# Down product with two of four chunks of h as two fp32r parts, and one addition of squares on GpSimd

## The diff under test

The transposed down weights are stored as fp32r. Of the four chunks of h, chunks 0 and 1 are split into a high part (h rounded to fp32r) and a low part (the rest, also fp32r): ScalarE rounds chunk 0, VectorE rounds chunk 1 and forms both low parts. The parts lie in the buffers `qm` of the attention stage. The down product takes chunks 2 and 3 in fp32, and chunks 0 and 1 as four fp32r products. VectorE's first addition of squares moves to the end of the same round, the second goes to GpSimd, except that of the last group. ScalarE squares before it rounds the next x.

```diff
-        wdT = sb("wdT", [P, FC, P])
+        wdT = sb("wdT", [P, FC, P], F32R)
...
+        h_parts = [buf[:, :, :, :, :].rearrange("p u a j s -> p (u a j s)").rearrange("p (k c n) -> p k c n", k=2, c=2)
+                   for buf in qm]
...
+            def sum_pairs(g):
+
+                pool.wait_ge(f_sqp, g + 1)
+                need(pool, f_ss, g)
+                pool.tensor_tensor(sq_sum[:, :], sq_pair[:, 0, :], sq_pair[:, 1, :], ALU.add).then_inc(f_sqs, 1)
+
             def ffn_step(i, parity):
                 if exists(i - 2):
                     ffn_root(i - 2)
+                if exists(i - 1) and not (isinstance(i, int) and i == GROUPS):
+                    sum_pairs(i - 1)
...
+            def round_chunk(g, parity):
+                act.wait_ge(f_gelu, g * 2 + 1)
+                act.copy(h_parts[parity][:, 0, 0, :], h[parity][:, 0, :]).then_inc(f_hi0, 1)
+
...
                 if exists(i):
                     gelu(i, parity)
+                    round_chunk(i, parity)
+                    squares(i, parity)
                 if exists(i + 2) and not (isinstance(i, int) and i == 0):
                     ffn_hi(i + 2, parity)
-                if exists(i):
-                    squares(i, parity)
...
-            def square_sum(g):
+            def split_chunks(g, parity):
+
+                parts = h_parts[parity]
+                dve.wait_ge(f_gelu, g * 2 + 1)
+                dve.tensor_copy(parts[:, 0, 1, :], h[parity][:, 1, :]).then_inc(f_hi1, 1)
+                dve.wait_ge(f_hi1, g + 1)
+                dve.tensor_tensor(parts[:, 1, 1, :], h[parity][:, 1, :], parts[:, 0, 1, :].bitcast(F32), ALU.subtract)
+                dve.wait_ge(f_hi0, g + 1)
+                dve.tensor_tensor(parts[:, 1, 0, :], h[parity][:, 0, :], parts[:, 0, 0, :].bitcast(F32), ALU.subtract).then_inc(f_lo, 1)
+
+            def add_squares(g):
                 dve.wait_ge(f_sq, g + 1)
-                need(dve, f_ss, g)
+                need(dve, f_sqs, g)
                 dve.tensor_tensor(sq_pair[:, :, :], sq[:, 0:2, :], sq[:, 2:4, :], ALU.add).then_inc(f_sqp, 1)
-                dve.wait_ge(f_sqp, g + 1)
-                dve.tensor_tensor(sq_sum[:, :], sq_pair[:, 0, :], sq_pair[:, 1, :], ALU.add).then_inc(f_sqs, 1)
+                if isinstance(g, int) and g == GROUPS - 1:
+                    dve.wait_ge(f_ss, g)
+                    dve.wait_ge(f_sqp, g + 1)
+                    dve.tensor_tensor(sq_sum[:, :], sq_pair[:, 0, :], sq_pair[:, 1, :], ALU.add).then_inc(f_sqs, 1)
...
             def ffn_step(i, parity):
-                if isinstance(i, int) and i == GROUPS:
-                    square_sum(i - 1)
                 if exists(i - 2) and not (isinstance(i, int) and i == GROUPS + 1):
                     mean_square(i - 2)
-                if exists(i - 1) and not (isinstance(i, int) and i == GROUPS):
-                    square_sum(i - 1)
+                if exists(i):
+                    split_chunks(i, parity)
                 if exists(i - 2):
                     scale(i - 2, parity)
                     if isinstance(i, int) and i == GROUPS:
                         mean_square(i - 1)
                     finish(i - 2, parity)
+                if exists(i):
+                    add_squares(i)
...
             def ffn_down(g, parity):
                 pe.wait_ge(f_gelu, g * 2 + 2)
+                pe.wait_ge(f_lo, g + 1)
...
-                    for c in range(FC):
-                        last = pe.matmul(dst, h[parity][:, c, P * t:P * t + P], wdT[:, c, :], start=c == 0, stop=c == FC - 1)
+                    for c in (2, 3):
+                        pe.matmul(dst, h[parity][:, c, P * t:P * t + P], wdT[:, c, :].bitcast(F32), start=c == 2, stop=False)
+                    for k in range(2):
+                        for c in range(2):
+                            last = pe.matmul(dst, h_parts[parity][:, k, c, P * t:P * t + P], wdT[:, c, :],
+                                             start=False, stop=k == 1 and c == 1)
                     if late == GROUPS - 1 and t % 2 == 1:
                         last.then_inc(f_last, 1)
-                    if late is not None and t == (2, 1)[late - GROUPS + 2]:
+                    if late is not None and t == 2:
                         sum_squares(g)
```

More of the change, by code:

```diff
@@ L199, in program @@
         f_sq, f_sqs, f_down, f_ss, f_y = (sem(n) for n in ("f_sq", "f_sqs", "f_down", "f_ss", "f_y"))
+        f_hi0, f_hi1, f_lo = sem("f_hi0"), sem("f_hi1"), sem("f_lo")
         d_out = [sem(f"d_out{i}") for i in range(2)]
```

## The program it belongs to

```python
def _ternary_linear(x, w):
    alpha = jnp.mean(jnp.abs(w))
    w_t = jnp.sign(w) * (jnp.abs(w) > 0.5 * alpha).astype(w.dtype)
    w_q = w + jax.lax.stop_gradient(w_t - w)
    d = x.shape[-1]
    rms = jnp.sqrt(jnp.sum(x * x, axis=-1, keepdims=True)) / jnp.sqrt(jnp.asarray(d, x.dtype))
    x_norm = x / (rms + EPS)
    return jnp.einsum('bsd,fd->bsf', x_norm, w_q)
def _L0_ffn_ref(x, w_up, w_down):          # w_up: 512 x 128, w_down: 128 x 512
    h = jax.nn.gelu(_ternary_linear(x, w_up), approximate=False)
    return _ternary_linear(h, w_down)
x = x + jnp.tanh(g_xattn[0]) * attention(layernorm(x), ctx)
x = x + jnp.tanh(g_ffn[0]) * _L0_ffn_ref(_layernorm(x), w_up, w_down)
```

## The kernel as it stood

| | |
|---|---|
| time, median of 3 runs (lowest to highest) | 388.92 us (387.68 to 393.62) |
| profiled execution, its own time / its span | 391.03 us / 389.2 us |
| mean granted clock of TensorE | 0.977 |
| TensorE matmul busy | 366.2 us (94%) |
| TensorE weight load busy | 315.4 us (81%) |
| VectorE busy | 301.2 us (77%) |
| GpSimd busy | 228.1 us (59%) |
| ScalarE busy | 218.4 us (56%) |
| chain that ended last | PE 77%, DVE 12%, issue 4%, POOL 2%, DMA 2% |

### Profiler output for the unedited kernel

One profiled execution on the slowest core, in us unless ns is written; L12 is line 12 of the kernel. 1 busy time (PEld: TensorE's weight loads), 2 busy tenths in 40 slices (PEclk: granted clock), 3 DMA queues, 4 the chain that ended last, 5 costly groups with the idle time before them and its releaser, 6 DMA issues.

```text
span 389.2 us, 16955 instructions
## 1 busy us (share of the span) xinstructions
PE 366.2 (94%) x6676; PEld 315.4 (81%) x6676; DVE 301.2 (77%) x925; ACT 218.4 (56%) x358; POOL 228.1 (59%) x304
## 2 busy tenths in 40 slices
PE   7958999999999999999999999988797999999995
PEld 6846888888888888888888888766787898989895
DVE  6886799898898898988988988884256675657666
ACT  3315656566556646656565665553671757566670
POOL 5672465855856757658558653575383656566242
PEclk9979999999999999999999999999896999999999
DMA  6623232342242242232323120100001001010102
GB/s 168 162 78 81 73 99 60 89 105 56 74 114 54 67 114 49 79 85 67 90 63 79 37 57 18 43 3 2 2 1 56 27 29 54 27 54 27 56 27 83
DMA packets 56503, 24.42 MB, mean 63 GB/s; under 512 B 28752, under 2 KB 54288, under 8 KB 56464
## 3 DMA queue, kind: packets, MB, share of 16 engines
q1 hardware_dynamic: 55072, 23.41, 23.7%
q10 hardware_dynamic: 1392, 0.46, 0.6%
HBM read 11.27 MB, written 4.19 MB: 40 GB/s over the span
## 4 chain that ended last, share of the span: by engine, by line
PE 77%; DVE 12%; issue 4%; POOL 2%; DMA 2%; ACT 1%; DVEq 1%; SPq 0%; POOLq 0%; ACTq 0%
PE ps_o L953 16%; PE ps_o L1103 14%; PE ps_s L915 10%; PE ps_q L892 8%; PE ps_q L936 7%; PE ps_q L883 3%; PE ps_s L900 3%; DVE nmax L661 3%; PE ps_q L941 2%; PE ps_s L972 2%; PE ps_s L923 2%; PE ps_q L972 2%; PE ps_q L973 2%; PE ps_q L1117 2%; PE ps_s L973 2%
## 5 line engine op out<-in xcount | busy, mean ns | idle before, releaser
L470 ACT ACTIVATE prob<-ps_q,exp_sb 128x512 f32<-128x512 f32 x128 | 92.5, 774 | 88.1 <-PE ps_q L941 79.9
L661 DVE TENSOR_REDUCE nmax<-ps_s 128x8 f32<-128x512 f32 x128 | 82.3, 685 | 8.2 <-PE ps_s L915 5.1
L953 PE MATMUL ps_o<-v_b,prob 128*64 128x54 f32 x2048 | 79.5, 226 | 0.0
L953 PEld LDWEIGHTS ps_o<-v_b,prob 128*64 128x64 f32 x2048 | 67.3, 137 | 12.8 <-issue 2.9
L1103 PE MATMUL ps_o<-wdT,h 128*128 128x128 f32 x480 | 61.7, 290 | 2.7 <-DVE ctx_in L839 2.7
L1103 PEld LDWEIGHTS ps_o<-wdT,h 128*128 128x128 f32 x480 | 59.1, 204 | 3.3 <-ACT h L522 2.7
L915 PE MATMUL ps_s<-km,qm 128*128 128x256 f32 x256 | 51.8, 319 | 5.4 <-DVE nmax L661 4.1
L915 PEld LDWEIGHTS ps_s<-km,qm 128*128 128x128 f32 x256 | 36.0, 190 | 20.0 <-DVE v_b L652 7.8
L346 POOL TENSOR_TENSOR X<-X,attn 128x256 f32 (+1 forms) x32 | 23.3, 728 | 47.2 <-DVE attn L685 46.8
L936 PE MATMUL ps_q<-qm,km 32*64 32x256 f32 x1024 | 43.1, 391 | 1.6 <-DVE w_nthr L715 0.8
L415 POOL TENSOR_TENSOR rt<-mean_sq,half_exp 128x4 f32<-128x4 f32 x16 | 27.9, 1747 | 22.3 <-DVE mean_sq L806 22.1
(11 more groups left out here) (138 smaller groups left out, 704.4 us busy)
## 6 DMA issues: line engine op xcount, KB each, us to landing
X<-in_x SPq DMA_DIRECT2D x16, 256.0 KB, 2.9
ctx_in<-in_ctx SPq DMA_DIRECT2D x16, 256.0 KB, 3.2
qm<-q SPq DMA_DIRECT2D x64, 64.0 KB, 2.1
km<-k SPq DMA_DIRECT2D x61, 64.0 KB, 2.0
out<-ctx_in SPq DMA_DIRECT2D x15, 256.0 KB, 2.3
mask_rep<-in_mask_BxS_ik SPq DMA_DIRECT2D x32, 64.0 KB, 3.1
wu_in<-in_L_ffn_w_up SPq DMA_DIRECT2D x1, 256.0 KB, 5.7
wd_in<-in_L_ffn_w_down SPq DMA_DIRECT2D x1, 256.0 KB, 6.8
```

Source lines behind the costliest of these rows:

```text
L470: act.activation(prob[:, b].rearrange("p n s -> p (n s)"), ps_q[:, 512 * b:512 * b + 512], ACT.Exp, scale=cols[:, 0:1], bias=cols[:, 1:2]) ...
L661: dve.tensor_reduce(nmax[:, :, :, a], ps_s[:, 512 * (a % 2):512 * (a % 2) + 512].rearrange("p (h b s) -> p h b s", h=2, b=UB), AX.X, ALU.m ...
L953: last = pe.matmul(ps_o[64 * b:64 * b + 64, 512 * pair + 64 * n:512 * pair + 64 * n + VW], prob[:, pair * 2 + b, n, :], v_b[parity][:, at: ...
```

## On the chip

New time over old: 1.0087, so slower.

| | before | changed |
|---|---|---|
| median of 20 runs (lowest to highest) | 389.15 us (387.64 to 393.69) | 392.23 us (391.45 to 395.47) |
| ratio of changed to before, 95% interval | | 1.0087 (1.0064 to 1.0111) |
| profiled execution, span / mean granted clock | 389.2 us / 0.977 | 390.6 us / 0.983 |

The change made the kernel 0.9% slower. That is small, but clear of the noise, and the time lies just outside the range that was given.

What follows compares the result with a forecast made beforehand. TensorE was taken to bound the kernel where the change acts. From 388.9 us, about 1 us of gain in the products and 0 to 1 us added for first and last groups gave 388.0 us, range 380 to 392.

Steps and rivals of the forecast that it cites:

- TensorE's work: Feed-forward down product: 16 fp32r products 110 to 118 ns apart, gaining 0 to 0.13 us a group, 0 to 2 us in all.
- the 118 ns of the forecast: Down product before the change: 32 passes in 3.77 us, taken as 118 ns each.
- Both strong alternatives: Down product: load hides, 378.5 us (faster, 0.18), or fp32r streams at a quarter rate, 413 us (slower, 0.09).
- a hidden load: Down product: 16 products take about 65 ns, a group loses 0.85 us, kernel 378.5 us; chance of faster 0.18.
- a quarter-rate fp32r product: Down product: narrow fp32r product streams at 213 ns, adding 1.5 us a group, kernel 413 us; chance of slower 0.09.
- The split on VectorE: Feed-forward round: VectorE gains a copy and two subtractions, gives away a 0.69 us addition, at most +1.4 us.
- The added work stays in the slack: Feed-forward round: VectorE reaches 5.7 us, ScalarE about 4.8, GpSimd 5.2, within TensorE's 6.64 us.
- All stay below 6.6: Feed-forward round: VectorE, ScalarE and GpSimd each stay busy for less than 6.6 us, so TensorE still bounds.
- The last groups: First and last groups of the feed-forward stage: less slack there, so 1 us more was allowed.

## Looking back

### Why the prediction was wrong

The change splits two of the four chunks of h into two fp32r parts each and moves the second addition of squares from VectorE to GpSimd. The forecast was no change, 388.0 us with a range of 380 to 392. Measured were 392.23 us, 0.87% more than before. A round below is the work on one group of 512 tokens in the feed-forward stage.

- TensorE's work, right. The forecast took 16 fp32r products as no faster than the 16 fp32 passes that they replace, because the load of 128 weight columns stays, and gave a gain of 0 to 0.13 us a group. With the addition back on VectorE, where TensorE sets the round again, a down product took 3.72 us in place of 3.77, and the rounds 6.69 in place of 6.65. Within a down product, fp32 passes and fp32r products both average 112 ns from one to the next; the 118 ns of the forecast hold a longer first tile. The Trainium skill, "TensorE: Matmul & The Clock Gate", section "LDWEIGHTS (loading the stationary operand)", gives the time of a weight load as the columns divided by 1.2, in nanoseconds, which is 107 for 128; the distance from one instruction to the next is a little above that here, 112 ns, so the spacing agrees roughly with that figure, while the duration that the trace records for the load itself, 192 ns, does not.
- Both strong alternatives, given small chances: a hidden load would have made the down product some 0.85 us shorter, a quarter-rate fp32r product 1.5 us longer, and neither shows: it got 0.05 us shorter.
- The split on VectorE, mis-sized to the safe side: a copy and two subtractions less one addition were put at most at +1.4 us and measured 0.42 + 0.69 + 0.68 - 0.69 = +1.1.
- The step that failed: "The added work stays in the slack", with 5.7 us a round for VectorE, 5.2 for GpSimd, and "All stay below 6.6", TensorE's round. The busy times of VectorE and GpSimd were added up from durations that each has beside the old schedule. The new addition on GpSimd starts when the root ends, 0.4 us before VectorE starts the factor of the group. Two of its instructions with four columns then waited for GpSimd's long ones: the addition that writes `rt_eps` took 1.24 us in place of 0.16 and the product that writes `rs` 0.87 in place of 0.16, 1.8 us a round. GpSimd's addition itself took 1.62 us, where 1.04 were forecast. VectorE was busy for 6.75 us of a round instead of 4.35, became the engine that sets the round, and the round went from 6.65 to 7.13 us. Eight such rounds are 3.8 us.
- The last groups, allowed 1 us with the first ones, took 0.7 us more from group 14 on in the profile (13.75 in place of 13.0). About 0.3 of it comes with the changed order: it takes 13.3 us with neither split nor addition on GpSimd, and 13.2 to 13.3 with only one of the two. The other 0.45 appears only in the three kernels that have both there (13.7 to 13.8), as in the loop.

The main cause is thus the sum of two parts, each harmless to the round alone: VectorE's own new work (1.1 us a round) and the collision with GpSimd's addition (1.8 us a round, of durations that overlap in part). Together they took the round from 6.65 to 7.13 us. Shown by the runs: with the addition on GpSimd and no split, `rt_eps` is as long (1.23 us), but the rounds are 6.65 us and the kernel takes 388.5 us, as before. With the split and the addition on VectorE, `rt_eps` is 0.15 us, the rounds are 6.69 us, and the kernel took 388.7 us in 12 executions (ratio 1.0011, 0.9969 to 1.0053), though 393.2 us in 4 earlier ones, whose mean granted clocks were 0.969 to 0.982. With the addition on VectorE only in the eight loop rounds and all else as changed, they are 6.69 us and the kernel takes 390.3 us, 1.4 more than the kernel before and still not told apart from it (ratio 1.0025, 0.9983 to 1.0068). With the same work, but GpSimd's addition ahead of the root, the rounds are 6.81 us; its time, 393.7 us in 4 executions, was not shorter.

The evidence for the rounds is firm: the figure of 6.69 us (53.45 to 53.49 us for eight) came in three profiles of two kernels, the one with the addition on VectorE twice. The evidence for the total is weaker, since the times of single executions scatter by 6 us even in the kernel before (387.6 to 393.7), and two kernels with shorter rounds took 393 us and more in 4 executions each. What the change could have brought in these rounds is also seen: nothing, as the down product hardly got shorter.

### What to carry to other kernels

Slack of VectorE and GpSimd can't be added up separately: an instruction of a few columns with two SBUF inputs took up to 1.1 us longer here, the rest of what GpSimd ran at that moment, so ask where in the round the moved instruction will start and what starts with it. Splitting an fp32 product into two fp32r products gained nothing with 128 moving columns, where two passes became two products of the same spacing of 112 ns; a longer moving operand was not tried. And compare kernels by rounds at full clock in the trace, as well as by medians, where a stretch at half clock comes and goes.

### What the runs showed that was not expected

- The collision is not only with two-input instructions. With GpSimd's addition ahead of the root, VectorE's cast of 512 elements, with one SBUF input, went from 0.42 to 0.96 us on average.
- It goes both ways, and a part of it was in the kernel before: its root on GpSimd took 1.90 us on average beside VectorE's 1.23 us addition, and 1.09 in the changed kernel, where that addition had moved. GpSimd's normalising product (`xn`) took 1.04 us in the changed kernel and 1.84 in the one without the split, with VectorE's first addition beside it at 1.70 in place of 1.22.
- The granted clock in the first rounds of the stage differs between executions of one kernel: with the addition on VectorE its mean was 0.66 from 295 to 300 us in one profile and 1.00 in the other. For the kernel with the addition on VectorE, executions at a mean clock of 0.989 took 387.0 us and at 0.973 392.5 us, a larger difference than the change made. The clock does not tell all of it: two executions at 0.982 took 391.7 and 392.5 us.
